# Moving requests for rows and x ahead of weights, and sums to where their rows land, in an attention and mixture-of-experts layer

### Which function is being tuned?

```python
# x: 16 x 2048 x 2048
x = x + ln(dilated_attention(ln(x)))       # 16 heads of 128; segments of 512, every 2nd row per head
h = ln(x)
# T tokens, E=8 experts, 2 per token; F=1408, H=2048
scores = softmax(h @ gate_weight.T)
topk_w, topk_idx = top_k(scores, 2)
y  = sum over the 2 experts e of topk_w * ((silu(h @ Wg[e].T) * (h @ Wu[e].T)) @ Wd[e].T)
y += (silu(h @ Sg.T) * (h @ Su.T)) @ Sd.T  # shared expert, inner size 2816
out = x + ln(y)
```

### Which lines change?

Shared slabs are asked for six at a time, with x of a later step between. The rows of a routed block are requested a block earlier, ahead of the slabs of the block before it; for the first routed block, rows of two blocks follow the tenth slab instead of the third. The tables are computed in three pieces over several tiles, and the matmuls that use them move with them. In the last stage the routed sums begin at step 5 of 11 (for the first block at step 11), and the first xT load stands earlier in SyncE's order. In the attention steps the apply of the first norm comes ahead of the attention's tail.

```diff
+        def xt_at(k):
+            return 4 if k == NG + 1 else 1
...
-                    if k == NG and i >= 1:
-                        lists(i - 1)
-                    if k == NG + 1 and i == 4:
+                    if k == NG and i >= 2:
+                        lists(i - 2)
+                    if k == NG + 1 and i == 7:
                         lists(NG - 1)
-                    if k == NG + 1 and i == 6:
+                    if k == NG + 1 and i == 9:
                         tokens_of_blocks()
...
-                    if 1 <= i <= 4 and 1 <= k <= S0:
-                        block_transposes(k - 1, i - 1)
+                    if 0 <= i - xt_at(k) < 4 and 1 <= k <= S0:
+                        block_transposes(k - 1, i - xt_at(k))
...
+                        if i == 3:
+                            blocks_table1()
+                        if i == 4:
+                            blocks_table2()
+                        if i == 5:
                             split_ranks(NG - 1, 1)
                             one_hots(NG - 1)
-                            blocks_table()
-                        if i == 5:
+                        if i == 6:
+                            blocks_table3()
+                        if i == 8:
                             lists_out()
-                        if i == 7:
+                        if i == 10:
                             tokens_out()
...
-                    if B >= S0 and i >= 2:
-                        for n in range((i - 2) * 16 // 10, (i - 1) * 16 // 10):
+                    if B > S0 and 5 <= i <= NF:
+                        for n in (2 * i - 10, 2 * i - 9):
                             routed_sum(B - S0, n // 8, n // 4 % 2, n % 4)
+                    if B == S0 and i == NF:
+                        for n in range(14):
+                            routed_sum(0, n // 8, n // 4 % 2, n % 4)
...
-                if k < NG:
-                    attn_tail(k)
                 if k + 1 < NG:
                     ln1_apply(k + 1)
                 if k < NG:
+                    attn_tail(k)
                     attn_tail2(k)
...
                     for i in range(8):
                         shared_sum(B, i)
+                        if i < 2:
+                            routed_sum(B - S0, 1, 1, 2 + i)
...
-            for i in range(15):
-                load_shared(0, i)
             for k in range(NG - 2):
+                for i in range(6 * k, min(6 * k + 6, 15)):
+                    load_shared(0, i)
                 g.wait_ge(d_x1[k % 2], 32 * (k // 2 + 1))
                 g.wait_ge(v_xn2, 2 * k + 2)
                 load_x(k + 2)
             g.wait_ge(v_wix, 1)
             for j in range(R0, S0):
                 for i in range(15):
-                    if i == (3 if j == R0 else 0):
+                    if i == (10 if j == R0 else 0):
                         if j == R0:
                             g.wait_ge(v_tix, 1)
                             for p in range(2):
                                 g.wait_ge(d_xn2[p], 32 * (NG // 2))
-                        fetch_rows(j)
+                            fetch_rows(j)
+                        if j + 1 < S0:
+                            fetch_rows(j + 1)
                     slab_free(j - 1, i)
                     load_routed(j, i)
...
+                if B == S0 - 1:
+                    y.wait_ge(a_xt, 4 * S0)
+                    load_xt(0)
...
-            y.wait_ge(a_xt, 4 * S0)
-            load_xt(0)
```

More of the change, by code:

```diff
@@ L414, in _ @@
                         gate(k - 1)
-                    if k == NG and i <= 4:
-                        lists(10 + i)
+                    if k == NG and i <= 5:
+                        lists(9 + i)
                     if B >= 0:
@@ L510, in _ @@
                         residual(B - S0, 0)
-                    if 1 <= i <= 4 and 1 <= k <= S0:
-                        block_evict(k - 1, i - 1)
+                    if 0 <= i - xt_at(k) < 4 and 1 <= k <= S0:
+                        block_evict(k - 1, i - xt_at(k))
                     if i in (5, 6) and k + 1 < NG:
@@ L784, in exv, with blocks_table1 @@
                 return apx(tbe, n * 40, [[0, NR], [1, NE]])
-            def blocks_table():
+            A3 = apx(tmpa, 0, [[NE, NR], [1, NE]])
+            B3 = apx(tmpb, 0, [[NE, NR], [1, NE]])
+            def blocks_table1():
                 v.wait_ge(v_rk, NG)
-                A3 = apx(tmpa, 0, [[NE, NR], [1, NE]])
-                B3 = apx(tmpb, 0, [[NE, NR], [1, NE]])
                 mark(v.tensor_tensor(apx(tmpc, 0, [[16, NE], [1, 16]]),
@@ L805, in blocks_table, with blocks_table2 @@
                 mark(v.tensor_tensor(tb(2, 8), tb(1, 8), tb(0, 8), op=ALU.subtract))
+            def blocks_table2():
                 mark(v.tensor_tensor(A3, apx(cst, C_JB, [[1, NR], [0, NE]]), exv(1), op=ALU.is_ge))
@@ L835, in blocks_table, with blocks_table3 @@
                 i.then_inc(v_wix, 1)
+            def blocks_table3():
                 mark(v.tensor_tensor(B3, A3, apx(cnt, 0, [[0, NR], [1, NE]]), op=ALU.mult))
```

### Where does the old version spend its time?

How to read it: one execution, slowest core, us unless ns; L and a number is a source line. 1 busy time by engine, 2 the same in 40 slices (tenths; PEclk the granted TensorE clock), 3 DMA queues, 4 the chain that set the end, 5 groups by cost and what they waited for, 6 DMA issues and landing times.

```text
span 5051.7 us, 90576 instructions; the slowest of 8 cores (4936.9 to 5051.7 us)
## 1 busy us (share of the span) xinstructions
PE 4385.0 (87%) x35061; PEld 3299.1 (65%) x35258; DVE 1564.4 (31%) x4258; ACT 1070.6 (21%) x1939; POOL 757.0 (15%) x794
## 2 busy tenths in 40 slices
PE   1799999998799798989899899999985778778777
PEld 1577777766577575767677676767764556556555
DVE  3677777664000000000000000000002445445445
ACT  1344344431122121212122121212210011011011
POOL 0000000000222222222222222222210000000000
PEclk6899999999899899999999999999997889889888
DMA  9322333323717464191914555551156442442442
GB/s 168 93 87 81 89 101 101 101 85 75 148 45 140 98 126 101 56 168 54 180 51 100 132 110 130 114 128 50 39 110 146 158 156 105 158 159 103 156 159 101
DMA packets 174081, 563.18 MB, mean 111 GB/s; under 512 B 80992, under 2 KB 81248, under 8 KB 133984
## 3 DMA queue, kind: packets, MB, share of 16 engines
q0 software_dynamic: 113760, 290.78, 29.3%
q1 hardware_dynamic: 59904, 266.59, 13.9%
HBM read 1627.68 MB, written 199.23 MB: 362 GB/s over the span
## 4 chain that ended last, share of the span: by engine, by line
PE 68%; DMA 12%; DVE 11%; another core or an unknown queue 4%; issue 4%; DVEq 1%; ACT 1%; POOL 0%; SPq 0%; ACTq 0%; POOLq 0%
PE ps L288 46%; PE ps L311 19%; DMA fx<-x_d 5%; DMA xr<-xn_d,tix 3%; PE ps L336 2%; DVE st L652 2%; DMA out<-fy 1%; DVE fy L906 1%; DMA xb<-x 1%; DMA yr_d<-ys 1%; DVE fy L926 1%; DVE st L908 1%; DMA frb<-yr_d,rpo 1%; DVE xb L647 1%
## 5 line engine op out<-in xcount | busy, mean ns | idle before, releaser
L288 PE MATMUL ps<-xT,wgu 128*128 128x256 bf16 x24992 | 2816.9, 275 | 303.9 <-DVE act L576 259.5
L288 PEld LDWEIGHTS ps<-xT,wgu 128*128 128x128 bf16 x24992 | 2453.6, 99 | 634.0 <-issue 321.1
L311 PE MATMUL ps<-wdn,act 128*128 128x512 bf16 x6051 | 1382.7, 382 | 31.0 <-DVE fy L906 20.3
L576 DVE TENSOR_TENSOR act<-sil,ps 128x256 bf16<-128x256 f32 x605 | 254.4, 421 | 2612.0 <-ACT sil L431 2334.7
L311 PEld LDWEIGHTS ps<-wdn,act 128*128 128x128 bf16 x6248 | 603.2, 98 | 698.4 <-issue 45.3
L431 ACT ACTIVATE sil<-ps 128x256 f32<-128x256 f32 x605 | 232.0, 384 | 2193.9 <-PE ps L288 2129.7
L1042 POOL DMA_INDIRECT wgu<-wgu_in,wix x429 | 425.1, 991 | 1201.0 <-PE ps L288 905.7
L469 ACT ACTIVATE xT<-ps 128x1024 bf16<-128x1024 bf16 x220 | 225.0, 1024 | 523.3 <-PE ps L336 523.3
L460 ACT ACTIVATE ys<-ps 128x512 f32<-128x512 f32 x440 | 261.1, 594 | 319.9 <-PE ps L311 286.3
L1046 POOL DMA_INDIRECT wdn<-wdn_in,wix x156 | 154.6, 991 | 828.2 <-PE ps L311 777.9
L336 PE MATMUL ps<-cmat,xr 128*128 128x128 bf16 x1760 | 138.3, 224 | 157.7 <-DMA xr<-xn_d,tix 154.1
(11 more groups left out here) (132 smaller groups left out, 1638.3 us busy)
## 6 DMA issues: line engine op xcount, KB each, us to landing
yr_d<-ys SPq DMA_DIRECT2D x156, 512.0 KB
ysh_d<-ys SPq DMA_DIRECT2D x64, 512.0 KB
fy<-ysh_d SPq DMA_DIRECT2D x32, 1024.0 KB, 10.4
out<-fy SPq DMA_DIRECT2D x32, 1024.0 KB, 5.7
wgu<-sgu_in POOLq DMA_DIRECT2D x22, 1024.0 KB
xb<-x POOLq DMA_DIRECT2D x32, 512.0 KB, 10.8
x_d<-xb SPq DMA_DIRECT2D x32, 512.0 KB, 5.0
xn_d<-xr SPq DMA_DIRECT2D x32, 512.0 KB, 3.5
```

The lines of the kernel that those rows point to most:

```text
L288: m = t.matmul(bank[:, part * 256:(part + 1) * 256], wgu[i][:, hc * 256 + part * 128: hc * 256 + part * 128 + 128], xT[:, hc * 256:(hc + 1 ...
L311: m = t.matmul(bank[:, :], act[:, fc * 256 + tt * 128: fc * 256 + tt * 128 + 128], wdn[h4][:, fc * 512:(fc + 1) * 512], start=(fc == 0), s ...
L576: v.tensor_tensor(act[:, i * 256:(i + 1) * 256], sil[n % 2][:, :], bank[:, 256:512], op=ALU.mult).then_inc(v_act, 1)
```

### How long did it take before?

| what | value |
|---|---|
| time, median of 3 | 5033.98 us |
| profiled execution | 5053.27 us |
| its span, slowest core | 5051.7 us (cores 4936.9 to 5051.7) |
| TensorE matmuls | 4385.0 us, 87% of the span, granted clock 0.939 |
| VectorE, ScalarE, GpSimd | 1564.4, 1070.6, 757.0 us |
| gate-up matmuls (L288) | 24992, 2816.9 us busy, 303.9 us idle before them |
| down matmuls (L311) | 6051, 1382.7 us busy, 31.0 us idle before them |
| bytes moved by the core's queues | 563.18 MB, mean 111 GB/s |

### What did the forecast say?

TensorE was taken to bound nearly every stage, so only its waits could be won: 5034 - 115 (last stage) - 20 (its first block) - 100 (rows) - 50 (start) = 4749, stated as 4740 us, between 4640 and 4840.

### Faster or slower?

The kernel now needs 5.6% less time.

The changed kernel takes 0.944 of the time before, 95% interval 0.9397 to 0.9485: 5034 us become about 4752. The profiled execution took 4762.24 us, on the same slowest core, core 2, at a span of 4760.7 us.

The account below looks back on a forecast made before the run.

Parts of the forecast that it names:

- the last stage: Last stage: routed sums begun later cut TensorE's waits for gated products, -115 us for its blocks and -20 for the first.
- the rows: Routed blocks, at expert changes: rows requested a block ahead win two thirds of 154.1 us of waits, -100 us.
- the start: Kernel start: x with six slabs ahead instead of fifteen cuts the 62.9 us wait to perhaps 10, -50 us.
- 8 us of wait: Last-stage block, sums at step 5: about 5.5 us of wait stays, plus 2.5 allowed for the second tile.
- the load of the second tile: Last-stage block: 2.5 us of remaining wait allowed for the second tile.
- 115 us for the blocks: Last stage: 5.7 us a block from shorter waits plus 1.5 from a steadier clock, -115 us.
- 20 for the first one: Last stage's first block: sums wait at step 11 instead, while results are still fetched, -20 us.
- a steadier clock: Last stage: 1.5 us a block won on top of the shorter waits.
- the repayment of the first block's late rows: Second routed block: its 24.5 us wait won, repaying the perhaps 40 us of the first block's rows behind ten slabs.
- Tables and the first routed rows: Table pieces save some 10 us; first rows behind ten slabs may cost 40, next block repays 24.5: about 0.
- The strongest way to the other side: All four places: transfers, not order, set the waits; first routed rows add 50 us: 5085 us; no separate chance given.

### Why the prediction came out right, and which of its terms did not

The forecast was 4740 us, in 4640 to 4840, against about 4752. The mechanisms were right, but that the sum came so close is in part luck: it had the last stage 17 us too low, the rows 53 and the start 9 too high, and had nothing for 29 us more. On core 2 the change won 269 us. Putting single parts back cost 152 us (the sums of the last stage), 47 (the rows of the routed blocks) and 41 (x at the start), 240 together. The other 29 are for the table pieces, the moved apply of the norm, the first xT load and the way the parts add; no run took these apart. Where the blocks begin in the two profiled executions, 291 us apart in all, places the gain: 43 us before the third shared block, 74 from the second to the last routed block, 15 from there to the second block of the last stage, 152 in the fifteen blocks behind it, and 7 in all the rest.

**Main cause: the routed sums stood in VectorE's order ahead of the load that they wait for.** A sum that waits for that load (fx, the residual input of the rows) holds up the gated products behind it, which TensorE needs: in one block VectorE stood 16.0 us for the load and TensorE 14.2 us behind it. The load lands 27 us after a block's first matmul, and it did so before and after. With the sums at step 2 TensorE ran four gate-up tiles and stood 14.2 us; with the sums at step 5 it ran seven and stood 4.2 us. A block fell from 75 to 65.35 us. With the sums alone put back to step 2, core 2 lost 152 of the 269 us, by the traces 142 us in the last fifteen blocks and 12 at the first; with the sums moved to step 6, it won 66 us more, and the wait for gated products in the last stage went from 67.7 to 3.8 us. The prediction had this mechanism, and had 115 us for the blocks and 20 for the first one, 135 against 152. It expected 8 us of wait to stay in a block, 2.5 of them for the load of the second tile; 67.7 / 15 = 4.5 us stayed, and no wait for the second tile came. It spread 219.8 us of waits over sixteen blocks, 13.7 each, though all but 1.2 us of them lie in fifteen, 14.6 each. Its 74.75 us a block was 1196 us divided by 16, for a stretch that starts inside the first block; that it is near the 75 us of a block is chance. It also took 1.5 us a block for a steadier clock, which the change did not bring: TensorE's busy time in one block was 59.10 us before and 59.21 after, because 4.2 us of standing were enough for the fall. These are the stretches around the wait, after the change (first the stretch and its length, at the end the granted clock, DMA share and GB/s):

```profile
4295.00:4312.60 17.60, 17.60 (x160) 15.55 (x160) 4.34 (x8) 2.75 (x6) 4.09 (x4) 1.00 0.96 343
4312.60:4316.80 4.20, 0.02 (x2) 0.03 (x2) 1.90 (x4) 0.38 (x1) 0.00 (x0) 0.96 0.97 399
4316.80:4320.00 3.20, 3.20 (x16) 2.33 (x17) 2.83 (x5) 0.00 (x0) 0.00 (x0) 0.53 0.28 77
4320.00:4324.00 4.00, 4.00 (x39) 3.58 (x37) 1.45 (x3) 0.38 (x1) 0.00 (x0) 1.00 0.86 350
```

The granted clock was full, 2.4 GHz, up to the wait, then 0.53 for 3.2 us, nearly the lower level of 1.2 GHz, then full again: 16 matmuls in 3.2 us where the next 4 us hold 39. The 1.5 us came only with the sums at step 6, where no wait stood among the gate-up tiles and a block's 352 gate-up matmuls took 38.84 us instead of 40.38.

One thing the change left: by the kernel's text a routed sum reads the gathered results and the shared part (fy), not fx. It waits for fx because the loads of fy and fx count on one semaphore. In the block shown fy had landed at 4310.5 us, 11.7 us after its request, and fx at 4314.7, so that a sum waiting for fy alone could have started some 4 us earlier, about as long as TensorE then stood. No run separates the two.

**Rows of the routed blocks: right cause, twice the size.** The forecast said that two thirds of 154.1 us of waits for rows would be won, 100 us. Putting the rows back cost 47 us; the rows' part alone, added to the kernel before, won 77, the wait of the second routed block included. Two things made the term too large, and a third may have. First, 25 of the 154.1 us belong to the second routed block, and the forecast counted them here and again as the repayment of the first block's late rows (as 24.5 us, from the line of a later expert change; the second block's own wait was 25.1). Second, behind the rows the slabs are late: rows that come in time leave 52.3 us of waits for the last four slabs of a fresh expert. At the first such change of expert in the changed kernel, TensorE's timeline reads:

```profile
1603.20 4.02 PE L316 MATMUL ps<-wdn,act 128*128 128x512 bf16 x11 [2.54 <-DMA wdn<-wdn_in,wix]
...
1611.81 4.83 PE L316 MATMUL ps<-wdn,act 128*128 128x512 bf16 x11 [4.15 <-DMA wdn<-wdn_in,wix]
...
1620.85 4.85 PE L316 MATMUL ps<-wdn,act 128*128 128x512 bf16 x11 [3.76 <-DMA wdn<-wdn_in,wix]
```

Three waits sum to 10.5 us, but each is followed by eleven matmuls in 4 to 4.9 us, at a granted clock of 0.61, 0.50 and 0.50, that take 2.54 us undisturbed at 1.00; so another 6 us go with them. One wait of 25 us had become a row of small ones, each with its slow start. Third, the profiled execution of before, from which the waits were read, was 31.6 us longer on core 2 than its usual one. That this is in these waits is not shown, but fits: they averaged 18.4 us at the seven expert changes there, and 15.4 with the rows put back.

**Start: right, a little large.** x of the third step no longer stands behind fifteen slabs; 41 us measured with its old place put back, 50 forecast. The longest wait there fell from 62.9 to 8.7 us, but TensorE's waits for ScalarE's copies of the transposed x grew by 15 us (4.4 to 19.9).

**Tables and the first routed rows: near the forecast of nothing on core 2.** From the start of the last shared block's gate-up to that of the second routed block core 2 took 169.7 us before and 167.6 after. The rows of the first routed block, requested behind ten slabs, cost 44.6 us (forecast 40), and the second block's 25 us were repaid. GpSimd's queue shows why: the rows were requested at 1194.50 us, right after ten slabs, and TensorE could go on at 1249.31, 55 us later; with three slabs ahead of them, the only change in another run, that wait was gone. The Trainium skill, "DMA: Bandwidth & Descriptors", section "Two DMAs through the same engine are not ordered", says that descriptors within one queue of an engine start in order; the trace fits that, with these 55 us. Yet with three slabs ahead only 8 us were left at the next block on core 2, and 4 to 21 on the others, for the slabs then came late: most of the wait changed hands. It is still not nothing: five of the eight cores were 25 to 39 us faster with three slabs, and core 2, the slowest, 15. Where those cores won the rest was not followed up.

**The strongest way to the other side** was that transfers, not order, set all waits. It was half true among the routed blocks, where waits for rows became waits for slabs (154.1 us of the one, then 52.3 of the other), and false in the last stage, where the loads kept their length and TensorE's wait still fell by 10 us a block.

### What carries over to other kernels?

On an engine that works in order, place the instruction that waits for a load by the time at which the load lands, counted from the start of the block, not by where its result is wanted; one step of 3.5 us too early here cost 4.4 us in every block (66 us over fifteen). Behind any wait for a small transfer that queues after large ones, ask what the next latest transfer is before booking the whole wait as a gain: 129 us of waits for rows at seven expert changes were worth 47. And when waits are read from a profile, compare that execution's span with the timed ones first, core by core.

### What did the runs show that was not expected?

Two cores of a pair, 2k and 2k+1, were slower in the last stage when they ran in step. In the run of the changed kernel whose first routed rows were requested after three slabs instead of ten, cores 2 and 3 stored their results 0.2 to 0.4 us apart. (Each core's times count from its own first instruction; how far apart two cores started is not in the profile.) The chain of waits of core 2, then of core 3:

```profile
4299.61 4.56 DMA out<-fy
4304.61 16.94 DMA fx<-x_d
4367.83 4.56 DMA out<-fy
...
4299.17 4.54 DMA out<-fy
4304.15 17.29 DMA fx<-x_d
4367.61 4.62 DMA out<-fy
```

and in the same execution core 0, then core 1, which ran 18 us apart:

```profile
4343.17 3.89 DMA out<-fy
4347.50 15.41 DMA fx<-x_d
4408.37 3.88 DMA out<-fy
...
4295.53 4.47 DMA out<-fy
4300.44 14.91 DMA fx<-x_d
4360.99 4.03 DMA out<-fy
```

In step the load takes 17 us and a block 68.2 to 68.4 us; apart, 15 us and 65.2 to 65.5. Three us a block are some 45 us over the stage; both cores of the pair then ended at 4786.5 us, where in another execution of the same kernel they took 4736.1 and 4709.1. In the profiled execution of the changed kernel it was cores 0 and 1 that ran in step (stores at 4330.76 and 4333.26 us, core 0's next at 4399.61, 68.9 us later). The Trainium skill, "HBM Reference", section "Specifications (TRN2)", says that the two cores of a pair share the bandwidth of one HBM, and gives about 358 GB/s to each when both stream. The traces agree in kind: from that store to the landing of that load, cores 2 and 3 in step moved 293 and 307 GB/s, cores 0 and 1 apart 367 and 358; in step they were below the figure of the page.

The other traces bear the pattern out. Of the thirty-two pairs in the eight profiled kernels four ran within 3 us of each other at the median of the blocks, and only in these did the load take 17 us or more at the median; in the other pairs it took under 16. One of the four belongs to the kernel before with the rows' part added: cores 0 and 1, 0.2 us apart, took 78 us a block, the other three pairs 74 to 76. No run forced a pair into or out of step, so the cause is argued, not shown.
